# Reordering the last two turns of a fused attention and expert kernel, and fusing its last norm

## The diff under test

In turns 8 and 9 VectorE does the routing of layer 1 ahead of the hidden products. The second set of weight rows goes to bank_pv instead of bank_d, and both sets are computed behind the last gate and up product. In turn 8 the output projection moves behind the weight rows, and the down product follows it at once, in step 3 instead of step 5. In turn 9 the down product is cut by its contraction into three parts (the shared chunk, chunks 0 and 1, chunks 2 and 3), each waiting for its own input, and accumulates in the two score banks. In all turns with a tail, the last norm is two fused steps on VectorE, (z - mean) * gain and then * rstd + residual; the two steps on GpSimd go. Cut to its core:

```diff
@@ -81,6 +81,7 @@
 
 PRE_STEPS = 9
 NORM_STEPS = 2
+LAST_STEPS = 3
 ROUTE_STEPS = 8
 
 
@@ -264,6 +265,10 @@
 
         def col(name, n=P):
             return cols[0:n, COLS.index(name):COLS.index(name) + 1]
+
+        def row_bank(r, m):
+
+            return bank_pv if r == 1 and m >= B - 2 else bank_d
 
         ident = mat("ident")
         sel_in = probT[0:E].rearrange("p a s -> p (a s)")[:, 0:E // 2 * P]
@@ -306,8 +311,7 @@
         u_full, u_read = sem("u_full"), sem("u_read")
         w_hi_ready = sem("w_hi_ready")
         diff_ready, tanh_ready, w_ready = sem("diff_ready"), sem("tanh_ready"), sem("w_ready")
-        resid_ready, norm_ready = sem("resid_ready"), sem("norm_ready")
-        gain_ready, out_ready = sem("gain_ready"), sem("out_ready")
+        resid_ready, out_ready = sem("resid_ready"), sem("out_ready")
 
         block = ctx.enter_context(nc.Block())
 
@@ -550,9 +554,13 @@
 
             def weight_rows(r, m):
 
-                take_d(f"WB{r}", m)
+                to = row_bank(r, m)
+                if to is bank_d:
+                    take_d(f"WB{r}", m)
+                else:
+                    wait(pe, o_copied, B * PAIRS)
                 for j in range(2):
-                    dst, pair = bank_d[:, j * S:(j + 1) * S], sel[:, (2 * r + j) * P:(2 * r + j + 1) * P]
+                    dst, pair = to[:, j * S:(j + 1) * S], sel[:, (2 * r + j) * P:(2 * r + j + 1) * P]
                     nc.tensor.matmul(dst, pair, wT_hi[:], start=True, stop=False)
                     mm = nc.tensor.matmul(dst, pair, wT_lo[:], start=False, stop=True)
                 mm.then_inc(d_full, 1)
@@ -564,6 +572,21 @@
                     for j in range(X1):
                         mm = nc.tensor.matmul(bank_d[:, t * D:(t + 1) * D], hid[:, j * S + t * P:j * S + (t + 1) * P],
                                               dn("wd", j), start=(j == 0), stop=(j == X1 - 1))
+                mm.then_inc(d_full, 1)
+
+            def last_down(m):
+
+                for i, j in enumerate((X1 - 1, 0, 1, 2, 3)):
+                    if i == 0:
+                        pe.wait_ge(s_read, B * HEADS)
+                        pe.wait_ge(u_read, m * NGU + X0 + 1)
+                    if i == 1:
+                        pe.wait_ge(d_free, d_use("WB0", m) + 1)
+                    if i == 3:
+                        pe.wait_ge(d_free, d_use("WB1", m) + 1)
+                    for t in range(T):
+                        mm = nc.tensor.matmul(bank_s[t][:, 0:D], hid[:, j * S + t * P:j * S + (t + 1) * P],
+                                              dn("wd", j), start=(i == 0), stop=(i == X1 - 1))
                 mm.then_inc(d_full, 1)
 
             def turn(b, has):
@@ -578,7 +601,7 @@
                     if pre and ahead >= HEADS and ahead % 2 == 0:
                         n = (ahead - HEADS) // 2
                         scores(n, b + 1, m_use(("KT", "QP1")[n], b, has))
-                    if moe and h == 3:
+                    if moe and h == 3 and b < B:
                         out_projection(b, has)
                     if pre and h == 12:
                         k_transposes(b, has)
@@ -610,11 +633,19 @@
                         q_transposes(PAIRS_AT[h], b, b, has)
                     if pre and h in FIRST_PAIRS_AT:
                         q_transposes(FIRST_PAIRS_AT[h], b + 1, b, has)
-                    if tail:
+                    if tail and b < B:
                         if h in (3, 4):
                             weight_rows(h - 3, m1)
                         if h == 5:
                             layer1_down(m1)
+                    if b >= B and h == 3:
+                        weight_rows(0, m1)
+                        weight_rows(1, m1)
+                    if b == B and h == 3:
+                        out_projection(b, has)
+                        layer1_down(m1)
+                    if b == B + 1 and h == 3:
+                        last_down(m1)
                     if moe and 7 <= h < 7 + X0:
                         expert_down(h - 7, m)
                     if pre and h in Q_AT:
@@ -847,8 +878,12 @@
 
                         act.wait_ge(d_full, d_use("DOWN", m1) + 1)
                         wait(act, out_stored, 16 * m1)
-                        nc.scalar.activation(norm[:].rearrange("p t d -> p (t d)"), bank_d[:, 0:T * D],
-                                             ACT.Copy).then_inc(d_free, 1)
+                        if b == B + 1:
+                            nc.scalar.activation(norm[:, 0, :], bank_s[0][:, 0:D], ACT.Copy)
+                            i = nc.scalar.activation(norm[:, 1, :], bank_s[1][:, 0:D], ACT.Copy)
+                        else:
+                            i = nc.scalar.activation(norm[:].rearrange("p t d -> p (t d)"), bank_d[:, 0:T * D], ACT.Copy)
+                        i.then_inc(d_free, 1)
                     if pre and h in Q_AT:
                         copy_q_round(Q_AT[h], b, has)
                     if pre and h == 6:
@@ -976,13 +1011,6 @@
                         wait(pool, out_ready, b - 2)
                         nc.gpsimd.tensor_tensor(resid[:], acc[:], krow("ln_b")[:, None, :].broadcast_to([P, T, D]),
                                                 ALU.add).then_inc(resid_ready, 1)
-                    if has["tail"] and h == 15:
-                        pool.wait_ge(norm_ready, b - 1)
-                        nc.gpsimd.tensor_tensor(norm[:], norm[:], krow("ln_g")[:, None, :].broadcast_to([P, T, D]),
-                                                ALU.mult).then_inc(gain_ready, 1)
-                        pool.wait_ge(gain_ready, b - 1)
-                        pool.wait_ge(resid_ready, b - 1)
-                        nc.gpsimd.tensor_tensor(norm[:], norm[:], resid[:], ALU.add).then_inc(out_ready, 1)
                     if piece_at(b, h) is not None:
                         split_lo(piece_at(b, h))
 
@@ -1025,7 +1053,7 @@
             pre_steps = Steps(dve, steps_pre, PRE_STEPS)
             norm_steps = Steps(dve, steps_norm, NORM_STEPS)
             route_steps = Steps(dve, steps_route, ROUTE_STEPS)
-            last_steps = Steps(dve, steps_last, NORM_STEPS)
+            last_steps = Steps(dve, steps_last, LAST_STEPS)
 
             def rsqrt_begin(steps, y, x, tmp):
 
@@ -1250,7 +1278,7 @@
                 dve.wait_ge(d_full, d_use(f"WB{r}", m) + 1)
                 dve.wait_ge(u_read, m * NGU + X0 + 2 + r)
                 h = hid[:, r * 512:(r + 1) * 512]
-                V.tensor_tensor(h, h, bank_d[:], ALU.mult).then_inc(d_free, 1)
+                V.tensor_tensor(h, h, row_bank(r, m)[:], ALU.mult).then_inc(d_free, 1)
 
             def last_stats(m):
                 last_steps.start(m)
@@ -1262,15 +1290,20 @@
                 for t in range(T):
                     stat = V.bn_aggr(o_mv[:, t, :], o_stat[:, t, :])
                 last_steps.link(stat)
+                V.tensor_scalar(o_var[:], o_mv[:, :, 1], LN_EPS, None, ALU.add).then_inc(o_guarded, 1)
+                for t in range(T):
+                    centred = V.scalar_tensor_tensor(out=norm[:, t, :], in0=norm[:, t, :], scalar=o_mv[:, t, 0:1],
+                                                     in1=krow("ln_g"), op0=ALU.subtract, op1=ALU.mult)
+                last_steps.link(centred)
                 last_steps.end()
-                V.tensor_scalar(o_var[:], o_mv[:, :, 1], LN_EPS, None, ALU.add).then_inc(o_guarded, 1)
 
             def last_scale(m):
                 dve.wait_ge(o_rooted, m + 1)
-                for t in range(T):
-                    i = V.tensor_scalar(norm[:, t, :], norm[:, t, :], o_mv[:, t, 0:1], o_rstd[:, t:t + 1],
-                                        ALU.subtract, ALU.mult)
-                i.then_inc(norm_ready, 1)
+                dve.wait_ge(resid_ready, m + 1)
+                for t in range(T):
+                    i = V.scalar_tensor_tensor(out=norm[:, t, :], in0=norm[:, t, :], scalar=o_rstd[:, t:t + 1],
+                                               in1=resid[:, t, :], op0=ALU.mult, op1=ALU.add)
+                i.then_inc(out_ready, 1)
 
             def turn(b, has):
                 att, pre, moe, tail = (has[n] for n in ("att", "pre", "moe", "tail"))
@@ -1291,6 +1324,11 @@
                             token_low("X1T", 1, 1.0, m1)
                         if h == 3:
                             weights_low(m1)
+                        if b >= B and h == 1:
+                            route_begin(1, m1)
+                            route_end(1)
+                        if b >= B and h == 2:
+                            route_weights(1, m1)
                         if h in (1, 2, 3):
                             gate_up(X0 + h - 1, m1)
                     if moe and 6 < h < 6 + X0:
@@ -1310,6 +1348,11 @@
                             route_weights(1, m1)
                         if h in (3, 4):
                             weight_hidden(h - 3, m1)
+                    if b >= B and h == 3:
+                        weight_hidden(0, m1)
```

(3 more changed lines are left out.)

## The program it belongs to

```python
# layer 0
out = softmax(q @ k.T * 8 + bias) @ v
y   = ln(out @ Wout, g_out)
x   = x + sum_e w0[e] * ((y @ W1[e]) * silu(y @ W3[e])) @ W2[e] + shared(y)
# layer 1
w1  = top2_normalised(softmax((x @ wt.T + cond @ wg.T) / 2))
z   = sum_e w1[e] * (leaky(x @ w_gate[e]) * (x @ w_up[e])) @ w_down[e]
z   = z + (leaky(x @ sw_gate) * (x @ sw_up)) @ sw_down
x   = x + (z - mean(z)) * rsqrt(var(z) + 1e-5) * ln_g + ln_b
```

## The kernel as it stood

| | us |
|---|---|
| runs before, median (lowest to highest) | 617.79 (615.02 to 620.78) |
| the profiled execution's own time | 618.2 |
| its span | 616.4 |
| TensorE matmuls busy | 536.5 (87%) |
| VectorE busy | 415.8 (67%) |
| ScalarE busy | 318.2 (52%) |
| GpSimd busy | 284.0 (46%) |

### Its profile

The page is one execution under the profiler, slowest core; times in us unless marked ns, Lnnn a source line. Parts: engine busy times, 40 slices in busy tenths (PEclk is TensorE's granted clock), DMA queues, the critical chain, the costliest instruction groups (busy, mean ns, idle before and its releaser), DMA issues.

```text
span 616.4 us, 12660 instructions
## 1 busy us (share of the span) xinstructions
PE 536.5 (87%) x4084; PEld 445.8 (72%) x4084; DVE 415.8 (67%) x1707; ACT 318.2 (52%) x1009; POOL 284.0 (46%) x389
## 2 busy tenths in 40 slices
PE   3578669999999999999999999999999889977964
PEld 2345446787788887887788777877888778867963
DVE  5763754686769855886689675867697467654752
ACT  2257675656555655566555656665556355511210
POOL 3596989362743665183618272546436100210001
PEclk9859788999999998999999999999999899987977
DMA  6530430101001010102010201020100101010000
GB/s 193 170 140 21 115 93 2 36 1 37 1 19 19 20 26 1 37 1 45 2 36 2 46 1 36 2 45 1 36 2 5 41 2 36 2 43 2 1 9 9
DMA packets 26497, 20.51 MB, mean 33 GB/s; under 512 B 1448, under 2 KB 24504, under 8 KB 26304
## 3 DMA queue, kind: packets, MB, share of 16 engines
q1 hardware_dynamic: 26432, 19.71, 12.1%
HBM read 18.50 MB, written 1.20 MB: 32 GB/s over the span
## 4 chain that ended last, share of the span: by engine, by line
PE 54%; DVE 18%; issue 8%; ACT 7%; POOL 7%; DMA 5%; SPq 1%; DVEq 0%; POOLq 0%; ACTq 0%
PE bank_d L540 8%; PE bank_s L421 7%; PE bank_m L462 5%; PE bank_pv L445 4%; PE bank_g L396 3%; PE bank_d L565 3%; DVE hid L1218 3%; PE bank_g L398 2%; PE bank_g L397 2%; ACT act_g L797 2%; POOL bias_b L274 2%; DVE prob L1061 2%; DMA hid<-in_split 2%; DVE acc L1241 2%; PE bank_u L398 2%
## 5 line engine op out<-in xcount | busy, mean ns | idle before, releaser
L778 ACT ACTIVATE prob<-prob,s_min 128x129 f32<-128x129 f32 (+1 forms) x256 | 114.3, 451 | 39.9 <-DVE s_min L1061 39.8
L1061 DVE CUSTOM_DVE_ANT_0 prob<-bank_s,bias_b 128x129 f32<-128x129 f32 (+1 forms) x256 | 80.8, 353 | 18.8 <-issue 18.6
L274 POOL TENSOR_TENSOR bias_b<-bias_all,mask_row 128x257 f32<-128x257 f32 x120 | 85.1, 709 | 13.5 <-DVE mask_row L1104 12.0
L787 ACT ACTIVATE probT<-bank_pt 128x384 f32<-128x384 f32 x128 | 62.1, 485 | 37.4 <-PE bank_pt L433 37.2
L540 PE MATMUL bank_d<-down,hid 128*128 128x128 f32 x576 | 77.7, 278 | 2.4 <-DVE acc L1241 2.0
L421 PE MATMUL bank_s<-kT,qT 64*128 64x129 f32 (+1 forms) x512 | 64.5, 373 | 15.9 <-DVE s_min L1061 14.9
L540 PEld LDWEIGHTS bank_d<-down,hid 128*128 128x128 f32 x576 | 70.8, 194 | 4.2 <-DVE acc L1241 4.2
L941 POOL TENSOR_TENSOR qn<-q_raw,rn 128x512 f32<-128x512 f32 x32 | 33.4, 1046 | 86.9 <-DVE rn L1041 86.9
L797 ACT ACTIVATE act_g<-bank_g 128x512 f32<-128x512 f32 x72 | 42.4, 588 | 59.3 <-PE bank_g L398 59.3
L1218 DVE SCALAR_TENSOR_TENSOR hid<-act_g,bank_g 128x512 f32<-128x512 f32 x72 | 49.4, 686 | 32.3 <-ACT act_g L797 32.1
L948 POOL TENSOR_TENSOR oT<-oT,r_rep 128x1024 f32<-128x1024 f32 x16 | 38.2, 2386 | 66.3 <-DMA r_rep<-bias_by_distance 64.5
(11 more groups left out here) (215 smaller groups left out, 1403.7 us busy)
## 6 DMA issues: line engine op xcount, KB each, us to landing
r_rep<-bias_by_distance SPq DMA_DIRECT2D x32, 256.0 KB, 4.3
hid<-in_split SPq DMA_DIRECT2D x9, 295.0 KB, 3.1
bias_all<-bias_by_distance SPq DMA_DIRECT2D x4, 512.0 KB, 5.8
down<-in_down SPq DMA_DIRECT2D x1, 1984.0 KB, 11.4
out<-norm SPq DMA_DIRECT2D x8, 128.0 KB, 3.8
x_sb<-in_x SPq DMA_DIRECT2D x1, 768.0 KB, 8.4
bias_b<-in_split SPq DMA_DIRECT2D x1, 584.0 KB, 4.9
oT<-in_rows SPq DMA_DIRECT2D x1, 384.0 KB, 5.7
```

Of the source, the lines that this page charges most:

```text
L274: engine.tensor_tensor(bias_b[:, h, SB1:SB1 + S + 1], bias_all[:, h, :], mask_row[:, SB1:SB1 + S + 1], ALU.add)
L778: i = nc.scalar.activation(p[:, at:at + w], p[:, at:at + w], ACT.Exp, scale=-1.0, bias=s_min[:, n % PROBS, t:t + 1], accum_out=s_sum[:, t, ...
L787: nc.scalar.activation(probT[:, h % 4, :], bank_pt[:, 0:3 * P], ACT.Copy).then_inc(pt_copied, 1)
L1061: i = V.tensor_tensor_reduce(out=prob[:, n % PROBS, at:at + w], in0=bank_s[h % 2][:, at:at + w], in1=bias_b[:, h, at:at + w], scale=1.0, s ...
```

## Measured

Faster: a run takes 1.3% less time than it did.

The changed kernel took 608.87 us (median of 4 runs, 604.27 to 612.02) against 618.34 us for the kernel before on the same occasion. The ratio is 0.9867, with a 95% interval of 0.9818 to 0.9917: 8.2 us faster by the ratio, 5.1 to 11.3 by its interval.

The account below looks back on a forecast made before the run. It took serial work to set the end in turns 8 and 9, and TensorE to be nearly always busy before them. Sum: 617.8 - 2.1 (turn 8) - 6.9 (turn 9) + 0.7 (norm) = 609.5 us, 8 in 10 between 605.5 and 614.0.

Parts of the forecast that it names:

- turn 8: Last turn but one, without attention: new order shortens the path from rescale's end to down product's end, about 2.1 us saved.
- the fused norm in the other turns: Seven turns with a norm: VectorE about 0.6 us more each, GpSimd 1.4 us less; 0.7 us charged in all.
- turn 9: Last turn, only the second expert layer: routing first, second bank, product in parts and shorter norm save 6.9 us.
- five pieces: Turn 8 after the rescale: hidden product 0.8, gate and up 1.5, rows 1.0, two products 5.4 and 3.7; 12.4 instead of 14.5 us.
- if VectorE isn't held: Turn 8: saving up to 3.8 us instead of 2.1 if GpSimd's rescale doesn't hold VectorE, as it held one routing step.
- Routing first: Turn 9: routing, which ended behind the hidden products, is put first and brings the path 1.4 us forward.
- The second bank: Turn 9: removes the weight rows' wait for the first weighting and their own time, 0.8 us.
- The product in parts: Turn 9's down product: of 20 matmuls at 0.206 us each, four remain behind the last weighting, 3.3 us less.
- The norm's end: End of turn 9: the norm's two GpSimd steps, 0.72 us each plus a gap, go, saving 1.5 us.
- The slower side: Fused steps held while GpSimd rescales, TensorE waiting some 2 us in each of seven turns: 623 us; slower given 0.03.
- The smaller worry: Turn 9: TensorE's clock stays at its lower level in more of the turn, costing about 1 us.

## Afterwards

### Why the time came out as predicted, though its terms were off

The measured outcome, 8.2 us faster by the ratio (608.87 us, with 609.5 forecast in 605.5 to 614.0), comes from the order of the last two turns, above all of turn 8: there 4.2 us of work no longer stand behind the rescale of the attention output, and the projection and the down product take 6.2 us instead of 9.2, because TensorE no longer pauses ahead of them and its clock stays up. With turn 8 alone in the new order the kernel took 0.9869 of the time before, 8.0 us less; with turn 9 alone 0.9944, 3.4 us less; with the fused norm alone 1.0051, 3.1 us more. The three add up to 8.3 us. The forecast was right in its total by luck: one gain was set too low (turn 8, 2.1 us against 6.9) and one cost too low (the fused norm in the other turns, 0.7 us against about 4.6), by similar amounts. With turn 9's 6.4 us instead of 6.9, the measured terms give 8.7 us less, near the 8.2 measured.

**Turn 8: I said 2.1 us; the trace shows 6.9.** The step was that from the end of GpSimd's rescale, ahead of the output projection, five pieces of 0.8, 1.5, 1.0, 5.4 and 3.7 us would end the down product after 12.4 us instead of 14.5. That the transposes, the gate and up product and the rows move out from behind the projection was right. The term that was mis-sized is the two products, 9.1 us, taken from the trace before as if their price were fixed. They took 3.84 and 2.40 us, 2.9 less, in all four traces with turn 8's new order (turn 8 alone, both orders with the old norm, the changed kernel twice). The order's other share was mis-sized too, as the next paragraph says. In the kernel before, TensorE idled 2.7 us ahead of the projection and the granted clock then fell to 0.50, the 1.2 GHz level, in the middle of it; it fell again after the pauses of 1.4 and 0.8 us ahead of the down product. In the new order no pause over 0.5 us lies in the 5 us ahead of the projection or between the two products, and the clock stays at 1.00, the 2.4 GHz level. That the idleness here is the cause was tested for the projection: with filler products in the gap of the otherwise old order, it took 3.74 us instead of 5.44. For the down product it is argued from the traces: 3.73 to 4.01 us in all four with the old order, where it follows a pause of TensorE, and 2.40 in all four with the new one. The Trainium skill ("TensorE: Matmul & The Clock Gate", section "What's actually happening") says that the throttled rate is the default and activity releases it; these rows agree, with 0.50 behind the pause and 1.00 with work ahead.

**The rest of turn 8: VectorE wasn't held.** I put 2.1 us on the work moved, up to 3.8 if VectorE isn't held by GpSimd's rescale, and took the lower figure; 4.2 was measured. The routing's last step, 2.12 us long before because it overlapped GpSimd's rescale, ran ahead of it and took 0.17. The gate and up product then ran under the rescale instead of behind it (544.30 to about 546.0, rescale from 543.41 to 545.79). The hidden product that overlapped the rescale, with one operand in PSUM, took its usual 0.69 us. The Trainium skill ("SBUF — State Buffer", section "Who interferes with whom") states that a VectorE instruction with two SBUF inputs contends with a GpSimd instruction that reads SBUF, and one with a single SBUF input outside the two-port modes doesn't; the 2.12 and the 0.69 us agree. From the rescale's end to the down product's end it took 7.4 us instead of 14.5. Of those 7.1 us 2.9 are the clock; the rest, 4.2, is work moved out from behind. The whole turn gained 0.3 us less than that, as the rescale ended 0.7 us later in its turn and the next transposes waited 0.3 us longer, while the experts behind them took 0.7 us less.

**Turn 9: I said 6.9 us; the trace shows 6.4.** Routing first was put at 1.4 us: the first rows came 9.9 instead of 11.3 us after the turn's transposes, 1.4. The second bank was put at 0.8: from the first rows to the last weighting 2.6 instead of 3.6, 0.9. The product in parts was put at 3.3 us: it ended 1.5 instead of 4.2 us behind the last weighting, 2.7. I had counted four of the twenty records behind that weighting. A float32 product leaves two records, so eight belong to the last part, and the part ahead of it had to wait for the first weighting, which ended only 0.6 us earlier. That 2.7 us came out at all is again the clock: the sixteen records behind the first weighting took 2.05 us at a granted clock of 1.00; at the 0.206 us each that I had read from the trace before they would have taken 3.3, so by this estimate the parts themselves are worth about 1.4 us and the clock 1.2. In all four traces with the old turn 9 the twenty records took 4.1 to 4.6 us, in all four with the new one 2.5 to 3.0; no run took clock and order apart there. The norm's end was put at 1.5 and measured 1.5.

**The norm elsewhere: I charged 0.7 us; its price was more.** It was charged from the extra work of VectorE less the relief of GpSimd. The norm alone made the kernel 3.1 us slower (0.6 to 5.7) although its end is 1.5 us shorter, so the other turns lose about 4.6 us (2.1 to 7.2 by the interval). With both orders, the old norm took 603.12 us and the fused one 610.85 on the same chip; the two ratios to the kernel before, 0.9811 and 0.9907, have intervals that overlap, but three of the four executions with the old norm are faster than each of the ten with the fused one. Together they say that the fused norm costs time as it stands. How is only partly shown. VectorE has 0.8 us more work in each turn, and in turns 2 to 6 of all three traces with the fused norm one gate and up product of TensorE starts 0.2 us late, because the hidden product that frees its bank stands behind the fused step: about 0.9 us in all. Some 1.5 us more stand in TensorE's wait for VectorE early in the turns (5.2 us over turns 2 to 7 with the fused norm, 3.7 with the old one, in the mean), with no run that ties it to the norm. The rest, about 2 us, is in no row that was found, and no run took the fused steps apart, so that part of the cause stays open.

**The slower side** that I named, fused steps held some 2 us by the rescale in each of seven turns, did not happen in that size: in turns 2 to 6 each second step took up to 0.90 us instead of the 0.34 that it takes elsewhere, under GpSimd's work on the queries and the mask and not under the rescale, and no first step took over 0.35. The smaller worry, more of turn 9 at the lower clock, did not happen either: the granted clock of turn 9 was 0.81, against 0.72 before.

### What to carry to other kernels

- Where a stage has pauses of TensorE, the durations of its matmuls in a trace include the clock that the pauses cost. A reordering that closes a pause gives back the pause and a part of what follows: here 2.9 us of 9.2. Read the granted clock over the rows before using them as prices.
- At a pipeline's drain, order the queues by what the last product needs: here routing, small transposes and weight rows went under or ahead of a wait instead of behind the large product, worth 4.2 us.
- An edit that shortens the end by moving work to a fuller engine is to be applied to the last turn alone first. Here the fused norm saved 1.5 us once and cost about 4.6 over the turns in which it had nothing to shorten.

### What was unexpected in the hardware

Ahead of the projection TensorE had idled 2.7 to 3.2 us in the traces with the old order, and the projection then took 5.44 to 6.65 us; without that idle time it took 3.7 to 3.8 us in every trace read here. A pause doesn't always bring the fall, nor does each fall follow a pause. In turn 7 of the changed kernel TensorE stood idle for 3.09 us (483.7 to 486.76) and the granted clock stayed at 1.00, while in the kernel before it fell to 0.50 behind the 2.52 us ahead of the same scores. In turn 3 of the kernel before it fell at 233.5 with no idle time over 0.4 us in the 6 us ahead of it, and that turn took 66.2 us, against 64.6 for turn 3 of the kernel with turn 9 alone reordered, where the clock stayed up. Executions of one kernel differed by more than the effects in question: the kernel before took 611.95 to 620.35 us in the 24 runs on one chip that the comparisons count, so single medians of changes of 3 us are to be read with their intervals alone. A float32 128x128 product leaves two matmul records of the same operands, which matters when work is sized from counts.
